# The preparation of a four-layer graph kernel runs beside its first strip, with beta added by GpSimd

## What was changed

The separate block is gone, and with it its classes. A class `Prep` puts the same work into the main block, in scratch room inside buffers that the strips use later. Before the strips VectorE does the starts of the windows, the scale of layer 0, the seven batches, the windows, and the one-hot columns of strip 0; the weights, the degrees and the check of totals come in numbered slots of strip 0 (`late`). The first gather and rank of rows is replaced by 96 host-strided heads for each group. In a batch VectorE multiplies by gamma, GpSimd adds beta, ScalarE forms the high part with Relu, and VectorE the low part. Tile batch k is waited for only in slot 7k of strip 0. The general path for odd graphs runs afterwards, when a flag asks for it. The gathered chunks start in slot 60 of layer 0 and slot 36 of later layers, instead of 28; their tiles come earlier in the order of projections; the ring of gathered rows has 17 places instead of 19.

```diff
--- before.py
+++ after.py
-CHUNKS_FROM, CHUNKS_TO = 28, SLOTS - 22
+CHUNKS_FROM, CHUNKS_TO = [60] + [36] * (LAYERS - 1), SLOTS - 22
...
+GATHERED_FIRST = 10
...
-RING = 19
+RING = 17
+POOL_ADDS = True
...
+WEIGHTS_AT, DEGREES_AT, TOTALS_AT = (14, 24), (22, 27), 40
...
-    for slot, tile in sorted(due):
+    for slot, tile in sorted(due, key=lambda job: (job[0] - GATHERED_FIRST * (job[1] >= DT), job[1])):
...
+                if strip.q == 0 and i % PT == 0:
+                    pe.wait_ge(prep.x_pieces, i // PT + 1)
+                if strip.q == 0 and i == DEGREES_AT[0]:
+                    prep.count_from(pe)
+                if strip.q == 0 and i == DEGREES_AT[1]:
+                    prep.place_degrees(pe)
+                if strip.q == 0 and i == TOTALS_AT:
+                    prep.check_totals(pe)
...
+        prep.gpsimd(pool)
+        pool.wait_ge(prep.chunks_in, 64)
+        pool.wait_ge(prep.w_lo, LAYERS)
...
+                if strip.q == 0:
+                    prep.late(dve, i)
...
+class Prep:
...
+    def gpsimd(self, pool):
...
+        pool.wait_ge(self.starts_ready, 1)
+        for c in range(WC):
+            part, i = c // WC1, c % WC1
+            pool.indirect_dma_start(
+                out=self.window[part][:, i, :], out_offset=None, in_=self.edges.rearrange("n (t o) -> (n t) o", o=1),
+                in_offset=bass.IndirectOffsetOnAxis(ap=self.start_i[:, c:c + 1].bitcast(U32), axis=0)
...
+        if POOL_ADDS:
+            for it in range(BATCHES):
+                pool.wait_ge(self.x_scaled, it + 1)
+                xt = self.x_t[:, self.batch(it)]
+                nc.gpsimd.tensor_tensor(xt, xt, self.gb[:, 1:2, :].to_broadcast([P, PT, D]),
...
+    def tensor(self, pe):
...
+        pe.wait_ge(self.made, 7)
+        pe.wait_ge(self.lo_ready, 1)
+        turn(0, self.lo, range(0, 4))
+        turn(1, self.lo, range(4, 8))
+        pe.wait_ge(self.key_ready, 1)
+        turn(2, self.key[0], range(0, 4))
+        turn(3, self.key[0], range(4, 8))
+        for g in range(SG // 2):
+            fast.count(pe, Strip(0, 0), g)
+        pe.wait_ge(self.abs_done, 1)
+        per = WL // D
+        for j in range(LAYERS * per):
+            layer = j // per
+            if j % (2 * per) == 0:
+                pe.wait_ge(self.copied, layer // 2 + 1)
+            last = nc.tensor.matmul(self.banks[layer // 2][:, layer % 2 * D:(layer % 2 + 1) * D], sh.ones[:],
+                                    self.w_abs[:, j * D:(j + 1) * D], start=(j % per == 0), stop=(j % per == per - 1))
+        last.then_inc(self.rows_done, 1)
+        for g in range(SG // 2, SG):
+            fast.count(pe, Strip(0, 0), g)
+        pe.wait_ge(self.key_ready, 2)
+        pe.wait_ge(self.copied, 4)
+        turn(2, self.key[1], range(0, 4))
+        turn(3, self.key[1], range(4, 5))
...
+    def scalar(self, act):
...
+        def high(it):
+            act.wait_ge(self.x_added, it + 1)
+            if it * PT + PT > NT - WL * LAYERS // D:
+                act.wait_ge(self.rows_done, 1)
+            nc.scalar.activation(fast.hp[:, 0, self.batch(it), 0, :], self.x_t[:, self.batch(it)],
+                                 ACT.Relu).then_inc(self.x_hi, 1)
+        self.copies = 0
+        act.wait_ge(self.made, 2)
+        for it in range(BATCHES + 1):
+            if it < BATCHES:
+                deviations(it)
+            if it > 0:
+                high(it - 1)
+            if it < BATCHES:
+                norm(it)
+            if it == 2:
+                copy(0, sh.lo_t, 0, 4)
+                copy(1, sh.lo_t, 4, 4)
+                copy(2, sh.key_t, 0, 4)
+                copy(3, sh.key_t, 4, 4)
+            if it == 3:
+                act.wait_ge(self.weights_in, 16)
+                nc.scalar.activation(self.w_abs, self.w_all, ACT.Abs).then_inc(self.abs_done, 1)
+                for j in range(SG // 4):
+                    fast.keep(act, Strip(0, 0), j)
+            if it == 4:
+                for j in range(SG // 4, SG // 2):
+                    fast.keep(act, Strip(0, 0), j)
+            if it == 6:
+                copy(2, sh.key_t, 8, 4)
+                copy(3, sh.key_t, 12, 1)
...
+    def vector(self, dve):
...
+        def scale_and_add(it):
+            xt = self.x_t[:, self.batch(it)]
+            dve.wait_ge(self.x_normed, it + 1)
+            nc.vector.tensor_tensor(xt, xt, self.gb[:, 0:1, :].to_broadcast([P, PT, D]),
+                                    ALU.mult).then_inc(self.x_scaled, 1)
+            if not POOL_ADDS:
+                dve.wait_ge(self.x_scaled, it + 1)
+                nc.vector.tensor_tensor(xt, xt, self.gb[:, 1:2, :].to_broadcast([P, PT, D]),
+                                        ALU.add).then_inc(self.x_added, 1)
+        def low(it):
+            dve.wait_ge(self.x_hi, it + 1)
+            nc.vector.scalar_tensor_tensor(out=fast.hp[:, 0, self.batch(it), 1, :], in0=self.x_t[:, self.batch(it)],
+                                           scalar=0.0, in1=fast.hp[:, 0, self.batch(it), 0, :], op0=ALU.max,
+                                           op1=ALU.subtract).then_inc(self.x_pieces, 1)
...
+        find_starts()
+        first_scale()
+        for it in range(BATCHES + 2):
+            if it < BATCHES:
+                moments(it)
+            if 1 <= it <= BATCHES:
+                scale_and_add(it - 1)
+            if it < BATCHES:
+                factors(it)
+            if it >= 2:
+                low(it - 2)
+            if it == 1:
+                windows(0)
+            if it == 3:
+                dve.wait_ge(self.made, 9)
+                dve.wait_ge(self.copied, 4)
+                for g in range(SG // 2):
+                    fast.hot(dve, Strip(0, 0), g)
+            if it == 4:
+                for g in range(SG // 2, SG):
+                    fast.hot(dve, Strip(0, 0), g)
+            if it == 5:
+                windows(1)
+            if it == 6:
+                compare()
+    def late(self, dve, slot):
...
+        if slot in (16, 20, 30, 33):
+            layer = (16, 20, 30, 33).index(slot)
+            dve.wait_ge(self.w_hi, layer + 1)
+            nc.vector.scalar_tensor_tensor(out=self.w_half(layer, 1), in0=self.w_all[:, layer * WL:(layer + 1) * WL],
+                                           scalar=self.w_scale[:, layer:layer + 1], in1=self.w_half(layer, 0),
+                                           op0=ALU.mult, op1=ALU.subtract).then_inc(self.w_lo, 1)
...
```

More of the change, by code:

```diff
@@ L30 @@
 SG = SW // GD
-GP = 112
-GC = NG // GP
-GW = -(-NS * SG // GP)
+WC = -(-NG // P)
+WC1 = -(-NS * SG // P)
+STEP = 16
+NEAR = 96
 SPREAD = 4.0
@@ L865, in jobs_of @@
     due = [((i // 2 + 1) * NT + PROJECT_AT, i) for i in range(DT)]
-    due += [(chunk_slot(PAIR_LAST[(i - DT) // 2]) + 1 + PROJECT_AT, i) for i in range(DT, NT)]
+    due += [(chunk_slot(layer, PAIR_LAST[(i - DT) // 2]) + 1 + PROJECT_AT, i) for i in range(DT, NT)]
     slots, last = [], 0
-    for slot, tile in sorted(due):
+    for slot, tile in sorted(due, key=lambda job: (job[0] - GATHERED_FIRST * (job[1] >= DT), job[1])):
         if slot > SLOTS:
@@ L879 @@
 JOB_AT = {job.slot: job for job in JOBS}
-ORDER = [job.order for job in sorted(JOBS[:NT], key=lambda job: job.tile)]
-FINISHED = [job.tile for job in JOBS[:NT]]
-STRIP_JOBS = [max(ORDER[2 * s], ORDER[2 * s + 1]) + 1 for s in range(NS)]
-PAIR_JOBS = [max(ORDER[DT + 2 * p:DT + 2 * p + 2]) + 1 for p in range(PAIRS)]
-PAIR_AT = {chunk_slot(PAIR_LAST[p]) + 1: p for p in range(PAIRS)}
+FINISHED = [[job.tile for job in JOBS[layer * NT:(layer + 1) * NT]] for layer in range(LAYERS)]
+STRIP_JOBS = [[max(FINISHED[layer].index(i) for i in (2 * s, 2 * s + 1)) + 1 for s in range(NS)]
+              for layer in range(LAYERS)]
+PAIR_JOBS = [[max(FINISHED[layer].index(i) for i in range(DT + 2 * p, min(DT + 2 * p + 2, NT))) + 1
+              for p in range(PAIRS)] for layer in range(LAYERS)]
+PAIR_AT = [{chunk_slot(layer, PAIR_LAST[p]) + 1: p for p in range(PAIRS)} for layer in range(LAYERS)]
 TAIL = max(JOB_AT) - LAYERS * SLOTS + 24
 assert len(JOB_AT) == len(JOBS)
+assert all(JOBS[layer * NT + PAIR_JOBS[layer][p] - 1].slot - layer * SLOTS < slot
+           for layer in range(LAYERS) for slot, q in PAIR_AT[layer].items() for p in range(q))
+assert all(JOBS[layer * NT + STRIP_JOBS[layer][s] - 1].slot - layer * SLOTS < (s + 2) * NT
+           for layer in range(LAYERS) for s in range(NS))
 assert all(b.slot - a.slot >= STEPS - 1 for a, b in zip(JOBS, JOBS[2:]))
@@ L892, in groups_at, with chunks_at @@
     return range(min(SG, SG * h // COUNTS_END), min(SG, SG * (h + 1) // COUNTS_END))
-def chunks_at(slot):
-    first = max((slot - CHUNKS_FROM) * CH // (CHUNKS_TO - CHUNKS_FROM) - 2, 0)
-    return [c for c in range(first, min(first + 6, CH)) if chunk_slot(c) == slot]
+def chunks_at(layer, slot):
+    first = max((slot - CHUNKS_FROM[layer]) * CH // (CHUNKS_TO - CHUNKS_FROM[layer]) - 2, 0)
+    return [c for c in range(first, min(first + 6, CH)) if chunk_slot(layer, c) == slot]
```

(123 more changed lines are left out.)

853 lines of the change are left out of this document (396 added, 457 removed).

## The program it belongs to

```python
h = relu((x - mean(x)) * rsqrt(var(x) + eps) * gamma + beta)
def sage(h, Wl, b, Wr):
    agg = segment_sum(h[src], dst) / max(degree, 1)
    return agg @ Wl.T + b + h @ Wr.T
x1 = layernorm(x + sage(h, L0))
h = relu(sage(x1, W1)); h = relu(sage(h, W2)); h = sage(h, W3)
out = layernorm(x1 + h)
```

## Baseline

| what | value |
|---|---|
| profiled execution, its own time | 2141.67 us |
| its span in the trace | 2139.9 us |
| TensorE busy | 1909.3 us (89%) |
| VectorE, ScalarE, GpSimd busy | 1104.2, 470.3, 1314.6 us |
| mean granted TensorE clock | 0.952 |
| one pair of one-hot blocks on VectorE, two groups | 355 + 286 ns, 480 pairs |
| one split-off low weight part on VectorE (L269) | 1284 ns, 4 times |
| one scaling of a VectorE batch by gamma (L312) | 2007 ns, 7 times |

### One profiled run, no edit

One profiled execution on the slowest core, in us unless ns is written; L12 is line 12 of the kernel. 1 busy time (PEld: TensorE's weight loads), 2 busy tenths in 40 slices (PEclk: granted clock), 3 DMA queues, 4 the chain that ended last, 5 costly groups with the idle time before them and its releaser, 6 DMA issues.

```text
span 2139.9 us, 54030 instructions
## 1 busy us (share of the span) xinstructions
PE 1909.3 (89%) x22342; PEld 1703.3 (80%) x22342; DVE 1104.2 (52%) x3869; ACT 470.3 (22%) x966; POOL 1314.6 (61%) x1348
## 2 busy tenths in 40 slices
PE   1004999999999989999999989999999899999998
PEld 1001888888888878999999979999999789999997
DVE  6885777778778533333343323333333234444444
ACT  3223545455545300000000100100011001111111
POOL 3303566666666237777777177777775377777771
PEclk8555999999999999999999999999999999999999
DMA  4524465565656555666666456666666467766771
GB/s 140 172 86 104 168 220 185 186 233 182 236 181 226 211 198 194 240 238 214 208 244 243 159 184 236 240 227 207 229 241 209 175 205 252 248 225 232 261 254 58
DMA packets 144385, 436.09 MB, mean 204 GB/s; under 512 B 36096, under 2 KB 92800, under 8 KB 136208
## 3 DMA queue, kind: packets, MB, share of 16 engines
q1 hardware_dynamic: 80240, 258.68, 32.5%
q0 software_dynamic: 63904, 173.94, 26.5%
HBM read 343.67 MB, written 88.83 MB: 202 GB/s over the span
## 4 chain that ended last, share of the span: by engine, by line
PE 81%; DVE 4%; DMA 3%; POOL 1%; issue 1%; ACT 1%; SPq 0%; DVEq 0%; ACTq 0%
PE f_ps_agg L1059 55%; PE f_ps_proj L1028 12%; PE f_ps_gather L1047 8%; PE f_ps_build L1002 4%; PE f_ps_root L1012 2%; DMA f_msg<-h_dram,chunk_src 1%; POOL f_msg L1179 1%; DMA f_res<-in_x_dram 1%; ACT f_a L1114 1%; DVE f_hot_key L1201 1%; DVE f_hot_lo L1204 1%; DMA h_dram<-hp 0%; DVE f_y L1230 0%; DMA f_deg_n<-f_deg_dram 0%; DVE f_y L1236 0%
## 5 line engine op out<-in xcount | busy, mean ns | idle before, releaser
L1179 POOL DMA_INDIRECT f_msg<-h_dram,chunk_src x1308 | 1277.8, 977 | 725.4 <-issue 342.1
L1059 PE MATMUL f_ps_agg<-f_a,hp 128*128 128x256 f16 x11760 | 1541.1, 273 | 0.6 <-ACT f_a L1114 0.6
L1059 PEld LDWEIGHTS f_ps_agg<-f_a,hp 128*128 128x128 f16 x11760 | 1054.1, 98 | 104.2 <-ACT f_a L1114 1.0
L1212 DVE TENSOR_SCALAR f_hot_dst<-iota,chunk_dst 128x82 f16<-128x82 f16 (+38 forms) x1308 | 325.6, 262 | 341.3 <-PE f_ps_gather L1047 331.5
L1047 PE MATMUL f_ps_gather<-f_hot_dst,f_msg 128*128 128x83 f16 (+40 forms) x6432 | 397.7, 187 | 26.3 <-DMA f_msg<-h_dram,chunk_src 18.9
L1047 PEld LDWEIGHTS f_ps_gather<-f_hot_dst,f_msg 128*128 128x128 f16 x6432 | 356.2, 97 | 57.5 <-issue 33.3
L1114 ACT ACTIVATE f_a<-f_ps_build 128x392 f16<-128x392 f32 x480 | 238.0, 498 | 283.2 <-PE f_ps_build L1002 271.2
L1230 DVE SCALAR_TENSOR_TENSOR f_y<-f_ps_proj,f_c_sum,vec 128x256 f32<-128x256 f32 x196 | 94.5, 482 | 332.9 <-PE f_ps_proj L1028 332.6
L1123 ACT ACTIVATE f_root_t<-f_ps_root 128x512 f16<-128x512 f32 x196 | 116.5, 595 | 565.2 <-PE f_ps_root L1012 561.0
L1002 PE MATMUL f_ps_build<-f_hot_key,f_hot_lo 128*128 128x196 f16 x960 | 202.1, 257 | 34.4 <-DVE f_hot_lo L1204 28.8
L1201 DVE TENSOR_TENSOR f_hot_key<-iota_wide,key_t 128x392 f16<-128x392 f16 x480 | 170.4, 355 | 13.0 <-PE f_ps_build L1002 11.2
(11 more groups left out here) (111 smaller groups left out, 768.8 us busy)
## 6 DMA issues: line engine op xcount, KB each, us to landing
f_a<-f_a_dram SPq DMA_DIRECT2D x45, 3136.0 KB
f_a_dram<-f_a SPq DMA_DIRECT2D x15, 3136.0 KB
f_msg<-h_dram,chunk_src POOLq DMA_INDIRECT x1308
h_dram<-hp SPq DMA_DIRECT2D x147, 128.0 KB
hp<-in_x_dram SPq DMA_DIRECT2D x7, 896.0 KB, 5.6
h_dram<-hp SPq DMA_DIRECT2D x7, 896.0 KB
f_res<-in_x_dram SPq DMA_DIRECT2D x49, 128.0 KB
f_x_dram<-f_res SPq DMA_DIRECT2D x49, 128.0 KB
```

Of the source, the lines that this page charges most:

```text
L1059: last = nc.tensor.matmul(self.ps_agg[:, strip.slot, k, :], self.hp[:, strip.layer % 2, h, part, k * P:(k + 1) * P], self.a_sb[:, strip.sl ...
L1179: pool.indirect_dma_start(out=self.msg[:, m % RING, :], out_offset=None, in_=self.h_dram[layer], in_offset=bass.IndirectOffsetOnAxis(ap=sh ...
L1212: nc.vector.tensor_scalar(self.hot_dst[:, m % HOT_RING, 0:CHUNK_WIDTH[c]], sh.iota[:, 0:CHUNK_WIDTH[c]], sh.chunk_dst[:, c:c + 1], None, A ...
```

## On the chip

The edit saved 3.0% of the run time.

The kernel after the change takes 2073.4 us (median, 2072.1 to 2078.4), the one before 2136.7 us: 63.3 us less. The ratio is 0.9704, with a 95% interval of 0.9681 to 0.9727. The two profiled executions stand at 2141.67 and 2072.1 us, the one of before at the upper end of its runs and the one of after at the lower end of its own, so the two traces differ by 69.6 us.

A forecast was written before the change was run, and what follows sets the result against it. The prediction took TensorE to bound the kernel from strip 0 on, so that strip 1's start counts: 2136 - 77 (earlier strip 1) - 5 (gathered rows) + 2 (end test) = 2056 us, range 2030 to 2086 us.

The forecast's parts named there:

- TensorE bounds the rest and the products stay as they are: Strips: TensorE bounds the kernel once strip 0 starts; the change does not shorten products, only when strip 1 can begin counts.
- strip 0 can begin near 95 us: Start of strip 0: TensorE may begin near 95 us, but its first count waits for VectorE to get there.
- the preparation ends on VectorE near 118 us: Preparation before strip 0: with the start near 10 us, VectorE finishes it near 118 us.
- a loop of 12 us over four engines: Each batch: gamma 2.0 us, beta about 4, high part about 2, normalisation 4.1, 12 us in all.
- some 9 us of VectorE: Each batch: VectorE's own work, some 9 us, set against the 12 us loop.
- 20 us of one-hot columns: Batches three and four: they also carry the one-hot columns of strip 0, 20 us together.
- the 4 estimated: Each batch: GpSimd's addition of beta, about 4 us, estimated from its 128-element cast of 289 ns.
- the sum: Preparation: start near 10 us, batches of 12 us, 20 us of one-hot columns in two; end near 118 us.
- strip 0 takes some 42 us: Strip 0: 20 us of one-hot columns and about 17 us of moved work on VectorE make it 42 us, not 30.
- gathered rows give back 5 us: TensorE's 18.9 us of waits for gathered rows: later chunks and new projection order may give back 5 us.
- the test at the end costs 1 to 2: End of the kernel: the test there adds 1 to 2 us.
- the forecast of 80 us: Whole kernel: 77 us from strip 1 beginning earlier and 5 from gathered rows, less 2 for the end test.

## Afterwards

### Why the kernel became faster, and why by less than was predicted

The main cause: TensorE's strips wait for a preparation that is shorter now. Strip 0 is over at 174.5 us, where it was 238.9 us, and these 64.4 us are as much as the whole measured gain of 63.3. They are 40.6 us less work on VectorE ahead of strip 1 and 23.8 us less idle time on it, of which one trip of the degrees through DRAM had been 16.1 us. The overlap that gives the change its name is the smaller part: with every piece of the preparation held ahead of strip 0 the kernel took 2083.7 us, so about 53 us come from less and denser work, the new timing of the gathered rows and a strip 0 that runs at a higher clock (2.5 us), and about 10 from laying it beside the strip (5 by the end of strip 0 in the traces). How the 53 us divide is read from the traces; no run took them apart. Waiting for all seven batches before the first product changed nothing clear of the noise (2076.7 us against 2073.4, intervals overlapping).

That TensorE bounds the rest and the products stay as they are: right. TensorE is busy 1907.0 us, against 1909.3.

That strip 0 can begin near 95 us but its first count waits until VectorE leaves the preparation: right in kind. It ran one slot at 104.1 us and the next at 132.8 us.

That the preparation ends on VectorE near 118 us: wrong, and this is the step that failed; it ended at 131.6 us. The forecast took GpSimd's addition for work beside VectorE's own, in a loop of 12 us over four engines (gamma, beta, high part, normalisation) around some 9 us of VectorE, with 20 us of one-hot columns on top in two of the rounds. The addition's size was right, 3.95 us against the 4 estimated, and the loop's nearly so: the one round that ended in a wait for it took 11.3 us. But the addition does not run beside VectorE's own work. In five batches VectorE's next two-input instruction stood still until the addition was over, 3.7 to 3.9 us for what takes 0.167 us alone, 18.6 us together. VectorE's own round, 7.4 us by its rows and not 9, became 11.1 us, and 12.1 us with the second windows. So from one multiplication by gamma to the next it took what the sum had, 11.3 and 12.1 us against 12, and 44.3 us against 44 for the two rounds with the one-hot columns. But in all but the first of these four rounds VectorE itself, with the stall in it, was the bound and not the loop (one of them held a wait of 4.8 us for TensorE's counts besides): that part was luck.

The 13.6 us by which the end was late lie mostly in waits at which the sum had nothing. The first round took 18.4 us, 6.4 above the 12: VectorE did 4.5 us of work on the first windows and waited 2.4 us for their rows, and then 6.1 us, because the first addition stood behind GpSimd's gathers of the windows. The last round took 14.4 us, with a wait of 3.9 us for keys from ScalarE. And the end waited 5.6 us for the high part of the last batch, behind the last addition, which took 5.67 us.

That giving beta to GpSimd costs time is shown: with beta added on VectorE, at 2.02 us a batch, the preparation ended at 113.8 us and the kernel took 2057.7 us, 15.7 us less. That the stall is a cause of it is shown by two edits together. With ScalarE's high part taken out of the loop and the stall left, the four last rounds stayed as they were and the kernel took 2073.3 us; with the statistics, which read one tensor, put beside the addition as well, three of these rounds fell by 2.4 to 3.5 us and it took 2063.0 us. An order that avoided the stall but put 2.7 us of other work into the loop over ScalarE and GpSimd took 2091.4 us, so loop and stall were nearly equal bounds, and taking away one alone could gain little. The other 5.3 us, from 2063.0 to 2057.7, have no run of their own. The Trainium skill, "SBUF — State Buffer", section "SBUF: two separate sides", says of the port pair that VectorE and GpSimd share that it is "an **exclusive lock**, not a bandwidth split", held for a whole instruction, which a VectorE instruction with two SBUF inputs needs when GpSimd's reads SBUF. By that rule, the traces agree in both directions: shift with two inputs waited, reciprocal and statistics with one, run inside an addition, did not (0.20 and 2.38 us), and in the last batch, where VectorE's low part began first, GpSimd's addition took 5.67 us, not 3.95.

That strip 0 takes some 42 us with 37 us of VectorE's work in it: right, 42 us (132.7 to 174.5) with 34.6 us busy on VectorE; held free of late work it took 28.8 us.

That gathered rows give back 5 us and the test at the end costs 1 to 2: near in size. TensorE's waits for the rows fell by 3.7 us (18.9 to 15.2), and by 8.6 us with those for their issue (25.3 to 16.7); the end costs 3.2 us. The forecast had nothing for what this displaces in layer 0: TensorE's waits while it builds the next matrices rose by 6.5 us (12.5 to 19.0), so that its idle time after strip 0 is the same, 52.2 us, in both traces.

Against the forecast of 80 us the two traces show 69.6: 12.6 us less from the start of strip 1 (64.4 us sooner, not 77), and 2.2 us more after it (5.2 us, not 3). The medians are 63.3 us apart, because the traced execution of before is the slowest of its four and that of after the fastest; these 6.3 us are scatter and no step of the account.

### What to carry to other kernels

Before handing work to GpSimd, look at which VectorE instructions will run beside it: one small instruction with two SBUF inputs right behind the hand-over costs VectorE the whole GpSimd instruction, and here the work was cheaper on VectorE. An instruction handed over also queues behind what GpSimd already has to do, and the next engine waits for it: 6.1 and 5.6 us here. If it must be handed over, put instructions that read one tensor and are not held up (statistics here) beside it. And before overlapping a preparation, price how much of it is needed at all: about 53 of the 63 us were there without the overlap.

### What the runs showed of the hardware that was not expected

A VectorE instruction of 7 elements took 3.9 us instead of 0.167 us beside a GpSimd addition of 3.95 us. A VectorE tensor_scalar of 640 float32, with one tensor input and SBUF on both sides, was held too, 4.13 us instead of 0.495, while reciprocal on 7 elements (0.20 us) and the statistics (2.38 us) passed inside an addition at their usual time. The Trainium skill, "GPSIMD Engine Reference", section "Specifications", names both kinds that contend, two-port modes and two SBUF inputs. For two inputs the runs agree; that the tensor_scalar ran in such a mode fits its 0.495 us, where VectorE's tensor_tensor on 640 elements took 0.82 us, but no run shows it directly. GpSimd is held in turn: an addition took 5.67 us, not 3.95, behind a VectorE instruction of 2.01 us, and its 16 selections into float16 blocks took 10.7 us beside the one-hot columns that VectorE makes in strip 0, and 16.2 us, with the additions on VectorE, beside comparisons, multiplications and additions over whole batches.
